# Another order of the same calls on four engines, in two transformer layers with quantised feed-forwards

### Which function is being tuned?

```python
x = x + cross_attention(layernorm(x), ctx, ctx, mask, w_q, w_k, w_v, w_o, b_o)   # 32 heads, 8 groups, causal
# feed-forward 1: silu gate, activations rounded to 8 bits, weights to -1, 0, 1
h = silu(bit_linear(n, w_gate)) * bit_linear(n, w_up)          # n = layernorm(x)
x = x + bit_linear(rms_norm(h, ln_weight), w_down)
# weight_quant: s = 1 / max(mean(|w|), 1e-5); clip(round(w * s), -1, 1) / s
# recurrence over the 64 rows (keys: layernorm(x), values: ctx), weights w, u for each feature
y = (A * p + E * vt) / (A * q + E)
x = x + y
# feed-forward 2: both products on values rounded to float8 e4m3
a = gelu(dot8(layernorm(x), w_gating[0])) * dot8(layernorm(x), w_gating[1])
x = x + dot8(a, w_linear)
```

### What was edited?

No call is added or removed and no call's body is changed; 4 lists are reordered. On GpSimd the four parts of a matrix are mostly put on, then taken off, in a row, and the calls of the stages stand at other places among them. VectorE's list has other places for w_constants, w_powers and w_mean, and swaps of neighbours in all stages. ScalarE's three load_table calls go from the start to places behind the first hidden tiles, between the two tiles of stage d and to the end. On TensorE keys, sums, maxima and c_turn(0) change places with their neighbours.

```diff
--- before.py
+++ after.py
@@ -349,50 +349,50 @@
             root(0, "a")
             root(1, "a")
             w_put_on(0, 0)
+            w_put_on(0, 1)
+            w_put_on(0, 2)
+            w_put_on(0, 3)
             w_take_off(0, 0)
+            w_take_off(0, 1)
+            w_take_off(0, 2)
+            w_take_off(0, 3)
+            a_bias(0)
+            a_bias(1)
+            w_put_on(1, 0)
             rates()
-            w_put_on(0, 1)
-            a_bias(0)
-            w_put_on(0, 2)
-            w_take_off(0, 1)
-            w_put_on(0, 3)
-            w_take_off(0, 2)
-            w_put_on(1, 0)
             w_put_on(1, 1)
-            w_take_off(0, 3)
             w_put_on(1, 2)
-            a_bias(1)
+            w_put_on(1, 3)
             root(0, "b")
-            w_put_on(1, 3)
+            w_put_on(2, 0)
+            w_put_on(2, 1)
             root(1, "b")
             w_take_off(1, 0)
             w_take_off(1, 1)
+            w_take_off(1, 2)
             b_weigh(0)
-            w_put_on(2, 0)
             b_mean_square(0, 0)
             b_mean_square(0, 1)
+            w_put_on(2, 2)
             b_rms(0)
+            w_take_off(1, 3)
             b_weigh(1)
+            b_mean_square(1, 0)
             b_down_scale(0)
-            b_mean_square(1, 0)
-            w_take_off(1, 2)
             b_mean_square(1, 1)
+            w_take_off(2, 0)
             b_rms(1)
-            w_put_on(2, 1)
+            w_put_on(2, 3)
+            b_down_scale(1)
             root(0, "c")
-            b_down_scale(1)
-            w_take_off(1, 3)
-            w_take_off(2, 0)
             keeps()
+            w_take_off(2, 1)
+            w_take_off(2, 2)
+            c_values_now(0)
             root(1, "c")
-            c_values_now(0)
-            w_put_on(2, 2)
-            w_take_off(2, 1)
             c_values_now(1)
-            w_take_off(2, 2)
-            w_put_on(2, 3)
+            w_take_off(2, 3)
             root(0, "d")
-            w_take_off(2, 3)
             root(1, "d")
 
         @block.tensor
@@ -660,33 +660,33 @@
             a_turn_x(0)
             a_keys_values(0)
             a_keys_values(1)
+            a_turn_keys(0)
             a_turn_x(1)
             a_queries(0)
-            a_turn_keys(0)
             a_queries(1)
+            a_turn_queries(0)
             a_turn_keys(1)
-            a_turn_queries(0)
             a_turn_queries(1)
             a_scores(0, 0)
             a_scores(0, 1)
             a_scores(1, 0)
+            w_add_rows(0)
+            a_turn_maxima(0)
             a_scores(1, 1)
-            a_turn_maxima(0)
-            w_add_rows(0)
             a_scores_by_key(0, 0)
-            a_scores_by_key(0, 1)
             w_add_rows(1)
             a_turn_maxima(1)
+            a_scores_by_key(0, 1)
             a_weigh_values(0, 0)
+            a_scores_by_key(1, 0)
             a_weigh_values(0, 1)
-            a_scores_by_key(1, 0)
+            a_scores_by_key(1, 1)
             a_weigh_values(0, 2)
             a_weigh_values(0, 3)
-            a_scores_by_key(1, 1)
+            a_weigh_values(1, 0)
             a_turn_heads(0)
-            a_weigh_values(1, 0)
+            a_weigh_values(1, 1)
             w_add_rows(2)
-            a_weigh_values(1, 1)
             a_output(0)
             a_weigh_values(1, 2)
             a_weigh_values(1, 3)
@@ -703,8 +703,8 @@
             b_down(0)
             b_turn_hidden(1, 0)
             b_turn_hidden(1, 1)
+            c_turn(0)
             b_down(1)
-            c_turn(0)
             c_turn(1)
             c_turn_back(0)
             d_turn(0)
@@ -848,76 +848,76 @@
             def d_out(t):
                 A.copy(d_o[:, t, :], bank[3 + t][:, 0:D])._wait_ge(E["d_dn"], t + 1).then_inc(E["d_o"], 1)
 
-            load_table(2, ACT.Exp)
-            load_table(3, ACT.Gelu_apprx_tanh)
+            a_take_values(0)
+            a_take_keys(0)
             a_take_x(0)
-            load_table(0, ACT.Exp)
-            a_take_values(0)
+            a_take_x(1)
             a_take_values(1)
-            a_take_x(1)
-            a_take_keys(0)
             a_take_keys(1)
             a_take_queries(0)
+            a_take_queries(1)
+            a_take_queries_turned(0)
             a_take_keys_turned(0)
-            a_take_queries(1)
             a_take_keys_turned(1)
-            a_take_queries_turned(0)
             w_add_columns(0, "ld_g")
             w_add_columns(1, "ld_u")
+            w_round(0, 0)
             a_exp(0, 0)
             a_exp(0, 1)
-            w_add_columns(2, "ld_d")
+            w_round(0, 1)
             a_exp(0, 2)
+            w_round(1, 0)
             a_exp(0, 3)
-            w_round(0, 0)
-            w_signs(0, 0)
             a_exp(1, 0)
             a_exp(1, 1)
-            w_round(0, 1)
+            w_signs(0, 0)
+            w_add_columns(2, "ld_d")
             a_exp(1, 2)
             a_take_heads(0)
             a_exp(1, 3)
-            w_round(1, 0)
+            w_round(1, 1)
+            w_signs(0, 1)
             w_keep()
-            w_round(1, 1)
+            w_signs(1, 0)
             w_round(2, 0)
-            w_signs(0, 1)
             a_take_heads(1)
-            w_signs(1, 0)
             w_signs(1, 1)
+            w_round(2, 1)
             w_signs(2, 0)
             b_take(0)
             b_silu(0, 0)
             b_silu(0, 1)
-            w_round(2, 1)
             b_squares(0, 0)
+            b_squares(0, 1)
             b_take(1)
-            b_squares(0, 1)
+            w_signs(2, 1)
             b_silu(1, 0)
-            w_signs(2, 1)
             b_silu(1, 1)
             b_squares(1, 0)
             b_squares(1, 1)
             b_take_hidden(0, 0)
             b_take_hidden(0, 1)
+            load_table(2, ACT.Exp)
             b_take_hidden(1, 0)
             b_take_hidden(1, 1)
             c_take_now(0)
             c_enter(0)
+            c_take_now(1)
             c_enter(1)
-            c_take_now(1)
             d_take(0)
             d_gelu(0, 0)
             d_gelu(0, 1)
             d_gelu(0, 2)
             d_gelu(0, 3)
             d_take(1)
+            load_table(3, ACT.Gelu_apprx_tanh)
             d_gelu(1, 0)
             d_gelu(1, 1)
             d_gelu(1, 2)
             d_gelu(1, 3)
             d_out(0)
             d_out(1)
+            load_table(0, ACT.Exp)
 
         @block.vector
         def _(dve):
@@ -1157,147 +1157,147 @@
 
             statistics(0, "a", "ld_x0")
             mean_and_variance(0, "a")
-            variance(0, "a")
             a_centre(0)
             statistics(1, "a", "ld_x1")
+            variance(0, "a")
+            masks()
             mean_and_variance(1, "a")
+            a_keys_low(0)
             variance(1, "a")
             a_centre(1)
-            a_keys_low(0)
             a_keys_low(1)
             a_values_low(0)
+            a_queries_low(0)
             a_values_low(1)
-            a_queries_low(0)
             a_queries_low(1)
-            masks()
+            w_powers(0)
+            w_constants(0)
+            a_maxima(0, 0)
             a_take_queries_turned(1)
-            w_powers(0)
-            a_maxima(0, 0)
             a_maxima(0, 1)
             a_maxima(0, 2)
             a_maxima(0, 3)
+            w_mean(0)
+            a_spread_maxima(0)
             a_maxima(1, 0)
-            a_spread_maxima(0)
-            w_constants(0)
             a_maxima(1, 1)
             a_maxima(1, 2)
             a_maxima(1, 3)
-            w_mean(0)
+            a_spread_maxima(1)
             a_low(0, 0)
+            w_mean(1)
             a_low(0, 1)
-            a_spread_maxima(1)
             a_low(0, 2)
+            w_powers(1)
             a_low(0, 3)
-            w_powers(1)
+            a_low(1, 0)
+            w_constants(1)
+            a_low(1, 1)
             a_inverse_sums(0)
-            w_constants(1)
             a_normalise_heads(0)
-            w_mean(1)
-            a_low(1, 0)
-            a_low(1, 1)
+            w_powers(2)
             a_low(1, 2)
-            w_powers(2)
             w_mean(2)
             a_low(1, 3)
             a_sum(0)
-            w_constants(2)
-            a_inverse_sums(1)
-            a_normalise_heads(1)
             statistics(0, "b", "a_x1")
             mean_and_variance(0, "b")
+            a_inverse_sums(1)
             variance(0, "b")
+            a_normalise_heads(1)
+            w_constants(2)
             b_centre(0)
             b_largest_of_x(0)
             b_scale(0)
             b_inverse_scale(0)
             b_factor(0)
             a_sum(1)
-            b_integers(0)
             statistics(1, "b", "a_x1")
             mean_and_variance(1, "b")
+            b_integers(0)
+            variance(1, "b")
             b_centre(1)
             b_scales(0)
-            variance(1, "b")
             b_largest_of_x(1)
             b_scale(1)
+            b_scales(1)
+            b_rms_scale(0)
             b_inverse_scale(1)
```

(48 more changed lines are left out.)

### What did one profiled run look like?

How to read it: one execution, slowest core, us unless ns; L and a number is a source line. 1 busy time by engine, 2 the same in 40 slices (tenths; PEclk the granted TensorE clock), 3 DMA queues, 4 the chain that set the end, 5 groups by cost and what they waited for, 6 DMA issues and landing times.

```text
span 95.6 us, 1548 instructions; the slowest of 8 cores (93.2 to 95.6 us)
## 1 busy us (share of the span) xinstructions
PE 63.7 (67%) x490; PEld 36.7 (38%) x490; DVE 74.3 (78%) x168; ACT 51.6 (54%) x92; POOL 53.5 (56%) x70
## 2 busy tenths in 40 slices
PE   2949968869837259099693938979360802897950
PEld 1319743334513156046240405345120302777520
DVE  0404559999699999997669888956999998579961
ACT  0795691779999192536899874048003000855310
POOL 6512000036899999987099899796593955200000
PEclk9999999995555555555999998599999995559999
DMA  1879999999998000000000000000000000000003
GB/s 19 232 192 292 305 309 339 350 355 301 322 319 326 24 0 0 0 0 0 0 0 0 7 3 0 0 0 0 0 0 0 0 0 0 7 0 3 0 0 109
DMA packets 2746, 9.12 MB, mean 95 GB/s; under 512 B 433, under 2 KB 1330, under 8 KB 1970
## 3 DMA queue, kind: packets, MB, share of 16 engines
q1 hardware_dynamic: 2304, 8.82, 29.0%
q10 hardware_dynamic: 434, 0.20, 0.7%
HBM read 8.75 MB, written 0.26 MB: 94 GB/s over the span
## 4 chain that ended last, share of the span: by engine, by line
DVE 36%; PE 21%; DMA 18%; ACT 10%; issue 7%; SPq 4%; POOL 1%; POOLq 0%
DMA raw<-in_w_down 18%; DVE soft L992 8%; PE bank L408 8%; DVE w_const L1020 4%; PE bank L643 4%; DVE late L1118 4%; PE bank L601 3%; DVE late L1096 2%; ACT tern L788 2%; DVE late L1106 2%; PE bank L580 2%; DVE w_const L1024 1%; ACT soft L807 1%; DVE soft L1150 1%; ACT b_hqT L818 1%
## 5 line engine op out<-in xcount | busy, mean ns | idle before, releaser
L408 PE MATMUL bank<-zeros 128*128 128x512 bf16 x70 | 21.9, 460 | 1.8 <-POOL half L269 1.8
L314 POOL TENSOR_TENSOR raw<-raw,q 128x512 f32<-128x512 f32 x4 | 5.5, 1379 | 11.6 <-DVE q L1024 11.6
L408 PEld LDWEIGHTS bank<-zeros 128*128 128x128 bf16 x70 | 7.7, 114 | 10.5 <-issue 6.4
L314 POOL TENSOR_TENSOR raw<-raw,w_const 128x512 f32<-128x512 f32 x8 | 11.6, 1448 | 0.0
L992 DVE TENSOR_TENSOR soft<-soft 128x512 f16<-128x512 f32 x8 | 9.8, 1267 | 0.9 <-ACT soft L780 0.9
L319 POOL TENSOR_TENSOR w<-raw,w_const 128x512 bf16<-128x512 f32 x8 | 10.1, 1273 | 0.1
L795 ACT ACTIVATE raw<-raw,winv 128x1024 f32<-128x1024 f32 x6 | 6.9, 1148 | 2.8 <-DVE winv L1013 2.8
L788 ACT ACTIVATE tern<-raw 128x2048 bf16<-128x2048 f32 x3 | 5.7, 1912 | 3.3 <-DMA raw<-in_w_gate 2.1
L525 PE MATMUL bank<-vbd,soft 128*128 128x18 bf16 x96 | 3.8, 176 | 5.5 <-DVE soft L992 5.4
L319 POOL TENSOR_TENSOR w<-raw,q 128x512 bf16<-128x512 f32 x4 | 7.0, 1753 | 0.1
L643 PE MATMUL bank<-d_xT,w 128*128 128x128 fp8e4 x64 | 5.5, 264 | 0.9 <-ACT d_xT L842 0.9
(11 more groups left out here) (156 smaller groups left out, 163.7 us busy)
## 6 DMA issues: line engine op xcount, KB each, us to landing
raw<-in_w_gating SPq DMA_DIRECT2D x2, 1024.0 KB, 15.0
raw<-in_w_gate SPq DMA_DIRECT2D x1, 1024.0 KB, 12.3
raw<-in_w_up SPq DMA_DIRECT2D x1, 1024.0 KB, 15.0
raw<-in_w_down SPq DMA_DIRECT2D x1, 1024.0 KB, 17.4
raw<-in_w_linear SPq DMA_DIRECT2D x1, 1024.0 KB, 23.5
lnw<-in_ln_w SPq DMA_DIRECT2D x1, 512.0 KB, 24.2
tail<-in_w_tail SPq DMA_DIRECT2D x1, 418.0 KB, 17.9
cb<-in_consts_b SPq DMA_DIRECT2D x1, 384.0 KB, 6.5
```

Source lines behind the costliest of these rows:

```text
L314: G.tensor_tensor(raw8[:, w, part], raw8[:, w, part], magic[w][:, part], ALU.add)._wait_ge(E["w_mag"], w + 1).then_inc(E["w_add"], 1)
L408: mm(bank[at][:], zeros[:, 0:P], zeros[:], start=True, stop=True)
```

### How long did it take before?

| what | before |
|---|---|
| time, median of 3 runs | 97.51 us (96.92 to 97.73) |
| profiled execution: time, span | 97.13 us, 95.6 us |
| VectorE busy | 74.3 us (78%), 168 instructions |
| TensorE busy | 63.7 us (67%), 490 instructions |
| GpSimd busy | 53.5 us (56%), 70 instructions |
| ScalarE busy | 51.6 us (54%), 92 instructions |
| chain that ended last | VectorE 36%, TensorE 21%, DMA 18%, ScalarE 10%, issue 7% |
| granted TensorE clock, slowest core | 0.821 |

### What was expected?

The prediction took VectorE, slowed beside GpSimd's additions, to set the end over most of the span. Recurrence -2.7, feed-forward +1.4 and late root +0.4 summed to -0.9 us, so 96.6 us, range 94.6 to 99.0.

### Faster or slower?

Faster: a run takes 3.0% less time than it did.

The kernel after takes 94.34 us, the kernel before on the same chip 97.25 us: a ratio of 0.9695 (95% interval 0.9629 to 0.9761), so about 2.9 us are gone. The predicted time was 96.6 us in a range of 94.6 to 99.0; the direction held, the size did not.

A forecast was written before the change was run, and what follows sets the result against it.

The forecast's parts named there:

- The attention: Attention stage: earlier put-on steps worth 0.6 us, cancelled by integers of tile 0 waiting behind statistics of 0.6 us; zero in sum.
- the earlier start of the put-on steps: Attention: the first put-on steps start some 4 us sooner and leave VectorE alone near 40 us, worth 0.6 us.
- statistics ahead of the first tile's integers: Attention: the integers of tile 0 now wait behind statistics of 0.6 us, which cancels the gain there.
- The feed-forward: First feed-forward, 47 to 65 us: later root, later hidden tile and moved clock-keeping products, about +1.4 us at the stage's end.
- a later root of the first tile: First feed-forward: a put-on step of 1.60 us between tile 0's mean square and its root; root expected 0.8 us later.
- ScalarE taking the hidden tile only after the squares: First feed-forward: tile 1's last gating comes behind the first integers; ScalarE's squares wait for it before the hidden tile is taken.
- ten clock-keeping products: First feed-forward: these products (3.53 us) stand behind the hidden tile and move with it; part of the +1.4 us.
- The recurrence: 65 to 82 us: two put-on steps done earlier; two scans fall from 1.65 to 0.69 us, additions shorten; -2.7 us.
- the late root of tile 1: Recurrence: two take-off steps ahead of this root, about 1.4 us more wait; +0.4 us for the rest not counted elsewhere.
- the additions around them: Recurrence: shorter additions around the scans, about 0.8 us gained, part of the -2.7 us.
- The moved table loads: Loads that leave the start: hidden later, or cost up to 1.28 us once.
- the prediction's way to the slower side: Late roots of both stages not made up; only 1 us of 2.7 comes back and the kernel takes about 98.7 us.

### Why the prediction named the right way and too small a gain

**The measured gain is mostly contention taken away.** The kernel became 2.9 us faster (97.25 to 94.34 us) because VectorE's steps with two operands in SBUF, and its long steps on 16-bit weights, now mostly run where GpSimd's additions (w_put_on, w_take_off) don't. With those additions cut to 8 of 512 columns the old order took 89.98 us and the new one 89.92 us: without them neither order has a measurable lead. On the profiled cores VectorE's busy time fell by 4.8 us for the same instructions.

**The attention was forecast at zero and gave 1.9 us: this is the step that failed.** The prediction put the earlier start of the put-on steps at 0.6 us gained and cancelled it by 0.6 us of statistics ahead of the first tile's integers. The second term was near (the stretch from the last a_low, the subtraction behind the softmax, to those integers grew by 0.8 us). The first was mis-sized. From the first to the last a_low the time went from 16.8 to 11.5 us, -5.3 us: the eight a_low steps fell from 9.0 to 6.8 us in sum (medians of the cores), VectorE's steps that make the rounding constants (w_powers, w_constants) from 8.5 to 6.9 us, and TensorE's wait for a_low from 5.4 to 1.1 us on the profiled cores; another 0.6 us, the spread of the second tile's maxima, only moved ahead of the first a_low. Against this the first a_low came 2.7 us later. Of this 1.1 us is the arrival of the second input tile (8.9 against 7.8 us): in the traces with the old VectorE list it came at 7.4 to 7.9 us, with the new one at 8.0 to 9.6 us, and why stays open. The page of the kernel before held the number for the estimate: a_low at a mean of 1267 ns in a group of 9.8 us, the largest on VectorE. The shortest of the eight took 0.68 us; 9.8 less 8 times 0.68 is 4.4 us, the most that the group had to give.

**The lever was one call.** Moving w_constants(0), on which GpSimd's first addition waits, ahead of the row maxima lets GpSimd round the first matrix beside these maxima, which VectorE reads from PSUM and which aren't slowed (678 and 674 ns). With that call put back and the rest of the new order kept, the kernel took 98.51 us, slower than the old order, and a_low 9.3 us in sum. The prediction expected the first put-on steps some 4 us sooner; the first came 2.3 us sooner, but the last take-off of that matrix was done at 28.2 in place of 40.7 us (medians of the cores). It did not ask beside which VectorE steps these eight steps would then stand.

**The feed-forward was forecast at +1.4 us and measured +1.4 us** (18.4 to 19.8 us; +1.3 us as the mean of the cores), but not for the reasons given, so that the match is in part luck. The prediction named a later root of the first tile, ScalarE taking the hidden tile only after the squares, and ten clock-keeping products (3.53 us before) moving along behind it. The root came 0.3 us later against the start of the stage on the profiled cores, not 0.8 us. ScalarE did take the first hidden half only after the squares. The clock-keeping products no longer bind, since they ended 0.76 us ahead of the second tile's hidden integers. The chain that ended last runs instead through three things that the prediction didn't price: the second tile's integers, which took 1.46 in place of 0.37 us beside GpSimd's weighting; a take-off of 1.16 us that stands directly ahead of the second tile's rms root; and, on three cores, slower products, below. The first tile's two steps of hidden integers grew as well, from 0.87 us together to 1.4 us, and on the same three cores to 1.9 us. No run here took one of these away alone, so how the 1.4 us divide stays open.

**The recurrence was forecast at -2.7 us, and +0.4 us for the late root of tile 1, and measured -2.1 us** (14.6 to 12.5 us; -2.4 us as the mean of the cores). The four scans fell from 4.8 to 2.95 us, -1.85 us, as the 1.9 us of the prediction; of its 0.8 us for the additions around them 0.5 us came (4.29 to 3.77 us in sum). With the two put-on steps and the old order of roots put back there the scans took 4.58 us and the kernel 97.07 us. The loss to the late root is real as well: with GpSimd's new list under the old VectorE list the second normalisation waited 1.36 us for its root, stage c gained nothing, and the kernel took 99.03 us. This was the prediction's way to the slower side, late roots that aren't made up; VectorE's new list has other steps to do in that wait, and left it at 0.40 us on the profiled core.

**The moved table loads were hidden,** as forecast. On the profiled core the one behind the first hidden tiles, at 58.74 us, is not on the chain that ended last, and the call in stage d found its table loaded and took 0.19 us. The last load, at 90.01 us, is beside the final store: from the end of VectorE's last sum to the end of the span it is 2.0 us in the kernel after and 2.1 us before, although the profile's chain ends with this load. Another load of 1.28 us, which ScalarE makes ahead of the first silu in both kernels, is on the chain of the kernel after (46.05 to 47.33 us), where before it ended together with the products that the silu waited for.

**Which pairs are slow.** The step a_low took 1.27 us as the median of the profiled core in the old order, mostly beside GpSimd's additions, and 0.68 us alone; the w_powers of the last matrix 2.17 us against 1.39 in the new order; and the row maxima 0.67 us throughout. That the maxima are spared isn't only because they read PSUM: the maximum over 1024 columns in SBUF (b_largest) took 1.22 us beside a put-on, and 1.22 us with the additions cut to 8 columns. The rows of VectorE and GpSimd in the kernel after:

```profile
51.43 1.22 DVE L1064 TENSOR_REDUCE bs<-b_hw 128x1 f32<-128x1024 f32 x1
...
51.86 1.16 POOL L314 TENSOR_TENSOR raw<-raw,w_const 128x512 f32<-128x512 f32 x1
```

The Trainium skill, "SBUF — State Buffer", section "Who interferes with whom", states that VectorE and GpSimd share one pair of SBUF ports, that a VectorE instruction with two SBUF inputs contends with a GpSimd instruction that reads SBUF, that tensor_scalar can in its two-port modes, and that tensor_reduce never does on trn2. The traces agree on who is slowed: a_low with its two SBUF inputs 1.27 against 0.68 us, the tensor_scalar steps w_powers 2.17 against 1.39 us and b_integers 1.46 against 0.37 us, and the reduction 1.22 us either way.

### What carries over to other kernels?

Where two engines slow each other, price a new order by pairs: which long step of one stands beside which of the other, and whether that pair is a slow one; the free duration of a step is the shortest of its group, and the group's busy time less count times that is the most an order can win on it. Look for pairs that the new order makes as well as for those it parts: here the second tile's integers went from 0.37 to 1.46 us. Look for work of the other class to put beside GpSimd (here the row maxima, a reduction), and for the one producer, here a step of 0.67 us, that decides when GpSimd may start. A new list for one engine alone can lose: GpSimd's list without the matching VectorE call gave a ratio of 1.013 to the kernel before (99.03 us), with it 0.977 (95.85 us).

### What did the runs show of the hardware?

- Contention costs both sides. GpSimd's put-on of 128x512 took 1.12 us on average for the first matrix in the kernel after and 1.50 us with w_constants(0) put back behind the maxima; the take-off 1.24 and 1.71 us. Cutting the 24 steps to 8 columns took 7.9 us off a kernel of 97.8 us (some of it by earlier roots) in which GpSimd is hardly on the critical chain (1% of the span).
- The granted TensorE clock fell in stage b of some cores. In the kernel after, TensorE idled about 1.55 us ahead of the second tile's integers, and in core 4 the clock granted from 51.7 to 55.2 us was 0.52, that is nearly all of it at the lower level, 1.2 GHz; the eight products took 3.50 us, and 1.89 us in core 0, where it was 1.00. The timelines of TensorE, core 4 and then core 0:

```profile
51.73 3.50 PE L580 MATMUL bank<-tern,b_qT 128*128 128x512 bf16 x8 [0.66 <-ACT b_qT L802]
```

```profile
51.42 1.89 PE L580 MATMUL bank<-tern,b_qT 128*128 128x512 bf16 x8 [0.66 <-ACT b_qT L802]
```

  In four of eight cores the products of one of the two tiles ran at the lower clock (5.4 us for both tiles in place of 3.8), before in none. In three of them it was the second tile's, and they needed 45.5 us from b_integers(0) to the last sum, the cores at full clock 44.1 to 44.6 us: 0.9 us or more is lost there. The cause is open. TensorE's idle times ahead of the second tile's products were 1.55 and 0.66 us after, and 0.24 and 1.39 us before in the profiled core; cores at full clock had the same 1.55 us. With GpSimd's new list alone, where the first of these idle times was 0.46 us, four cores had slower products of the second tile too (2.50 to 3.41 us). The idle time ahead of the first tile's integers parts the cores of the kernel after: 2.21 to 2.25 us in those three, 3.01 us in the one whose first products were slow, and 1.63 or 2.70 to 2.86 us in those at full clock. No run varied it alone.
